# An fp32 feed-forward, the causal mask as rows of the score product, and two head groups of the values product in one tile

## What was changed

The mask rows now serve the transposed scores too: where the diagonal block is computed, all 128 partitions of the stack are used, so that exponentials above the diagonal come out as zero, and POOL's masking is gone. The rows themselves are built differently (a tree of splits in place of groups of four). For it, each 256-column score product becomes two of 128 columns. The values products of two head groups add up in one 32-column tile: the second group's weights are shifted by nine columns, and the rest of the tile's columns are zero or belong to columns that are not read. So a batch takes one copy, four transposes and one normalisation. In the feed-forward the bf16 parts are gone, with all the work of splitting them; each product is one fp32 product over the pair's 512 columns.

```diff
-        HS = PX[:, 3:5, :].rearrange("p m (n t) -> p (m n) t", n=2)
-        HP = [PX[:, m:m + 3, :].rearrange("p m t -> p (m t)").bitcast(BF16)
-              .rearrange("p (n i t) -> p n i t", n=NF, i=3) for m in (0, 7)]
+        HS = [PX[:, m:m + 2, :].rearrange("p m (n t) -> p (m n) t", n=2) for m in (3, 0)]
         O2 = PX[:, 5, :].rearrange("p (s t) -> p s t", s=2)
         OUT = PX[:, 6, :].rearrange("p (s t) -> p s t", s=2)
-        OT = sb("OT", [P, 4, L])
-        RL = sb("RL", [P, T, H])
+        OT = sb("OT", [P, 2, L])
+        RL = sb("RL", [P, T * H // 2, 2])
...
-                        m = mm(out[:, i * L:(i + 1) * L], KS[s][0:KST, h, 0:P], QS[s][0:KST, h, :],
+                        mm(out[:, i * L:i * L + P], KS[s][:, h, 0:P], QS[s][:, h, 0:P], start=True, stop=True)
+                        m = mm(out[:, i * L + P:(i + 1) * L], KS[s][0:KST, h, 0:P], QS[s][0:KST, h, P:L],
                                start=True, stop=True)
                 else:
                     for i in range(4):
                         h = 8 * half + 4 * (w - 4) + i
-                        m = mm(out[:, i * P:(i + 1) * P], KS[s][0:KST, h, P:L], QS[s][0:KST, h, P:L],
+                        m = mm(out[:, i * P:(i + 1) * P], KS[s][:, h, P:L], QS[s][:, h, P:L],
                                start=True, stop=True)
                 m.then_inc(st_psum, 1)
-            def pv(b, half, g):
...
-                    m = pe.transpose(POUT[:, g * P:(g + 1) * P], OT[:, g, t * P:(t + 1) * P], ID[:, :])
+            def values(b, t, half, g, j):
+                at = 64 * (4 * half + j) + (32 - D - 1) * g
+                return VA[b % 4][:, t, :, :].rearrange("p h c -> p (h c)")[:, at:at + 32]
+            def pv(b, half):
+                pe.wait_ge(exp_done, 12 * b + 6 * half + 6)
+                if half == 0:
+                    wait(pe, x1_ready, b)
+                    pe.wait_ge(v_ready, b + 1)
+                px, cols = 6 * (b % 2) + 3 * half, half * L
+                for g in range(2):
+                    for j in range(4):
+                        mm(POUT[32 * j:32 * j + 32, cols:cols + L], values(b, 0, half, g, j),
+                           PX[:, px + g, j * L:(j + 1) * L], start=(g == 0), stop=False, skip_group_check=True)
+                    for j in range(4):
+                        m = mm(POUT[32 * j:32 * j + 32, cols + P:cols + L], values(b, 1, half, g, j),
+                               PX[:, px + 2, (4 * g + j) * P:(4 * g + j + 1) * P], start=False, stop=(g == 1),
+                               skip_group_check=True)
+                m.then_inc(o_psum, 1)
+            def turn_out(b):
+                pe.wait_ge(o_sb, b + 1)
+                for t in range(T):
+                    for half in range(2):
+                        at = t * L + half * P
+                        m = pe.transpose(POUT[:, at:at + P], OT[:, half, t * P:(t + 1) * P], ID[:, :])
                 m.then_inc(tr_psum, 1)
             def turn_heads(b):
-                pe.wait_ge(norm_done, 2 * b + 2)
+                pe.wait_ge(norm_done, b + 1)
                 for t in range(T):
...
             for s in range(B - 1):
                 front, tail = s + 3 < B, s > 0
                 for tick in range(12):
-                    if tick == 6 and tail:
-                        turn_out(s - 1, 1)
                     if tick == 7:
                         turn_max(s + 1, 0)
+                    if tick == 6 and tail:
+                        turn_heads(s - 1)
                     if tick == 8 and tail:
-                        turn_heads(s - 1)
-                    if tick == 10 and tail:
                         out_product(s - 1)
                     if tick == 10 and front:
...
                     if tick == 1:
                         turn_max(s, 1)
+                    if tick == 1 and tail:
+                        pv(s - 1, 1)
                     if tick == 3 and front:
                         y_product(s + 3)
-                    if tick == 3 and tail:
-                        pv(s - 1, 1, 0)
-                        pv(s - 1, 1, 1)
-                    if tick == 5 and tail:
-                        turn_out(s - 1, 0)
+                    if tick == 4 and tail:
+                        turn_out(s - 1)
                     if tick == 5 and front:
                         qk_product(s + 3)
                     scores(s, tick)
-                pv(s, 0, 0)
-                pv(s, 0, 1)
+                pv(s, 0)
...
                     pe.wait_ge(wb_ready, N_WB)
                     pe.wait_ge(m_sb, 2 * B)
                 else:
-                    pe.wait_ge(o2_parts, 5 * (p - 1) + 2)
+                    pe.wait_ge(o2_ready, 2 * p)
                 pe.wait_ge(x1_ready, 2 * p + 2)
                 for i in range(2):
                     b = 2 * p + i
...
             def h_product(p, n):
                 if p == 0 and n == 0:
-                    pe.wait_ge(sign_ready, 3)
+                    pe.wait_ge(sign_ready, 2)
                     pe.wait_ge(wb_ready, N_WB)
                 if p == 0 and n == 1:
                     pe.wait_ge(exp_done, 12 * B)
-                pe.wait_ge(o2_parts, 5 * (p + 1))
...
-                m.then_inc(h_psum, 1)
+                pe.wait_ge(o2_ready, 2 * (p + 1))
+                wait(pe, h_sb, NF * (p - 1) + n + 1 if p else 0)
+                mm(PH[n][:, :], SG1F[:, n * P:(n + 1) * P], O2[:, p % 2, :], start=True, stop=True) \
+                    .then_inc(h_psum, 1)
             def last_f_products():
-                pe.wait_ge(h_sb, 2 * NF * LAST + NF)
+                pe.wait_ge(h_sb, NF * (LAST + 1))
                 for i in range(2):
                     pe.wait_ge(f_scaled, LAST - 1 + i)
                     for n in range(NF):
                         m = mm(PF[(LAST + i) % 2][:, 0:L], SG2F[:, n * P:(n + 1) * P],
-                               HS[:, n, i * L:(i + 1) * L], start=(n == 0), stop=(n == NF - 1))
+                               HS[LAST % 2][:, n, i * L:(i + 1) * L], start=(n == 0), stop=(n == NF - 1))
                     m.then_inc(f_psum, 1)
             def f_product(p, n):
                 if n == 0:
                     wait(pe, f_scaled, p - 1)
-                if n % 2 == 0:
...
-                           start=(n == 0 and i == 0), stop=(n == NF - 1 and i == 2))
+                pe.wait_ge(h_sb, NF * p + n + 1)
+                m = mm(PF[p % 2][:, :], SG2F[:, n * P:(n + 1) * P], HS[p % 2][:, n, :],
+                       start=(n == 0), stop=(n == NF - 1))
                 if n == NF - 1:
                     m.then_inc(f_psum, 1)
...
             scores(B - 1, 0)
             decode_weights()
-            pv(B - 2, 1, 0)
+            pv(B - 2, 1)
             turn_max(B - 1, 1)
             scores(B - 1, 1)
-            pv(B - 2, 1, 1)
             scores(B - 1, 2)
             o2_product(0)
-            turn_out(B - 2, 0)
+            turn_out(B - 2)
             for n in range(3, 6):
                 scores(B - 1, n)
-            turn_out(B - 2, 1)
+            turn_heads(B - 2)
             scores(B - 1, 6)
             scores(B - 1, 7)
-            turn_heads(B - 2)
+            out_product(B - 2)
             scores(B - 1, 8)
             scores(B - 1, 9)
-            out_product(B - 2)
             scores(B - 1, 10)
             o2_product(1)
-            pv(B - 1, 0, 0)
+            pv(B - 1, 0)
             scores(B - 1, 11)
-            pv(B - 1, 0, 1)
             h_product(0, 0)
             h_product(0, 1)
             o2_product(2)
-            pv(B - 1, 1, 0)
+            pv(B - 1, 1)
             h_product(0, 2)
             h_product(0, 3)
+            turn_out(B - 1)
             h_product(1, 0)
-            pv(B - 1, 1, 1)
-            turn_out(B - 1, 0)
             h_product(1, 1)
+            turn_heads(B - 1)
+            f_product(0, 0)
+            f_product(0, 1)
+            out_product(B - 1)
             h_product(1, 2)
-            f_product(0, 0)
-            turn_out(B - 1, 1)
-            turn_heads(B - 1)
-            f_product(0, 1)
             h_product(1, 3)
-            out_product(B - 1)
             f_product(0, 2)
             f_product(0, 3)
-            h_product(2, 0)
             o2_product(3)
-            for n in range(1, 4):
+            for n in range(4):
                 h_product(2, n)
             for n in range(4):
                 f_product(1, n)
...
-            def take_out(b, half):
-                act.wait_ge(o_psum, 2 * b + half + 1)
-                wait(act, tr_psum, 2 * b)
-                nc.scalar.activation(OT[:, 2 * half:2 * half + 2, :].rearrange("p g t -> p (g t)"),
-                                     POUT[:, :], ACT.Copy).then_inc(o_sb, 1)
+            def take_out(b):
+                act.wait_ge(o_psum, 2 * b + 2)
+                wait(act, tr_psum, b)
+                nc.scalar.activation(OT[:, :, :].rearrange("p g t -> p (g t)"), POUT[:, :], ACT.Copy) \
+                    .then_inc(o_sb, 1)
...
```

(190 more changed lines are left out.)

52 lines of the change are left out of this document (5 added, 47 removed).

## The computation

```python
y = clip(einsum('blc,oc->blo', x * styles, weight) * dcoefs + bias)       # conditioning
q, k, v = heads(y @ Wq.T + bq), heads(y @ Wk.T + bk), heads(y @ Wv.T + bv)
q, k = rope(q), rope(k)
att = einsum('bhqd,bhkd->bhqk', q, k) / sqrt(8)
att = softmax(where(tril, att, -inf))
x = x + merge(einsum('bhqk,bhkd->bhqd', att, v)) @ Wo.T + bo
o2 = einsum('bsd,bde->bse', x, weight_b) + bias_b                          # weights decoded per batch
h = gelu(einsum('bsd,hd->bsh', o2, alpha1 * sign(w1)) + b1, approximate=False)
x = x + einsum('bsh,dh->bsd', h, alpha2 * sign(w2)) + b2
```

## The kernel as it stood

| what | value |
|---|---|
| time, median of 3 | 213.89 us (211.5 to 214.08) |
| profiled execution's own time | 213.34 us |
| its span | 211.6 us |
| busy: PE, DVE, ACT, POOL | 162.9, 163.6, 120.9, 102.6 us |
| mean granted clock of PE | 0.87 |
| POOL masking (L887), 48 instructions | 42.2 us |
| ACT copies of POUT (L705), 16 | 9.6 us |
| PE wide score products (L424), 128 | 26.0 us |
| PE narrow score products (L429), 128 | 14.6 us |
| ACT Gelu (L811), table load included, 21 records of that form | 14.8 us |
| start of the last batch's first hidden product | 169.65 us |
| last fp32 products (L578), from 204.47 | 3.73 us |

### One profiled run, no edit

The page is one execution under the profiler, slowest core; times in us unless marked ns, Lnnn a source line. Parts: engine busy times, 40 slices in busy tenths (PEclk is TensorE's granted clock), DMA queues, the critical chain, the costliest instruction groups (busy, mean ns, idle before and its releaser), DMA issues.

```text
span 211.6 us, 4133 instructions
## 1 busy us (share of the span) xinstructions
PE 162.9 (77%) x1503; PEld 110.4 (52%) x1506; DVE 163.6 (77%) x261; ACT 120.9 (57%) x240; POOL 102.6 (48%) x108
## 2 busy tenths in 40 slices
PE   2383459697999599599599599859799797198793
PEld 1131235385667478487377477646677443153252
DVE  1284698976967997997986986994965967979973
ACT  2533415865558467566565657644647599489150
POOL 6030590515934672772782772371433329938800
PEclk9998555967679799889979969996999999889699
DMA  4999597055217127035134433600000000000022
GB/s 98 392 312 210 144 205 150 5 150 102 76 29 152 29 74 155 5 99 132 28 104 84 76 89 65 150 1 5 0 5 3 0 3 0 0 3 2 0 99 99
DMA packets 13379, 17.63 MB, mean 83 GB/s; under 512 B 1639, under 2 KB 11223, under 8 KB 12421
## 3 DMA queue, kind: packets, MB, share of 16 engines
q1 hardware_dynamic: 13359, 17.37, 32.7%
HBM read 10.56 MB, written 5.37 MB: 75 GB/s over the span
## 4 chain that ended last, share of the span: by engine, by line
PE 47%; DVE 28%; ACT 8%; DMA 7%; issue 4%; POOL 3%; SPq 1%; ACTq 0%; DVEq 0%
PE POUT L445 8%; DVE MX L984 6%; PE PSM L392 6%; PE PST L424 6%; DVE RS L969 5%; PE PSM L390 4%; POOL RC L864 3%; PE POUT L449 3%; PE PST L429 3%; ACT PX L811 3%; DMA parts<-PARTS 3%; DMA KS<-parts 2%; DMA X<-xT 2%; PE PIN L373 2%; DVE PX L1103 2%
## 5 line engine op out<-in xcount | busy, mean ns | idle before, releaser
L984 DVE TENSOR_REDUCE MX<-PSM 128x2 f32<-128x512 f32 (+1 forms) x96 | 61.9, 683 | 13.3 <-PE PSM L392 13.0
L887 POOL TENSOR_SCALAR_AFFINE_SELECT PX<-PX 128x512 f32<-128x512 f32 (+1 forms) x48 | 42.2, 888 | 50.9 <-ACT PX L698 50.9
L698 ACT ACTIVATE PX<-PST 128x512 f32<-128x512 f32 x96 | 52.3, 595 | 9.2 <-PE PST L429 4.9
L392 PE MATMUL PSM<-KS,QS 128*128 128x128 bf16 x256 | 38.6, 241 | 2.6 <-DMA KS<-parts 2.2
L390 PE MATMUL PSM<-KS,QS 65*128 65x128 bf16 x128 | 24.7, 246 | 12.0 <-DVE MX L984 12.0
L392 PEld LDWEIGHTS PSM<-KS,QS 128*128 128x128 bf16 x256 | 23.6, 108 | 7.5 <-DMA KS<-parts 2.9
L424 PE MATMUL PST<-QS,KS 65*128 65x256 bf16 x128 | 26.0, 289 | 0.5 <-DMA QS<-NM 0.5
L969 DVE TENSOR_TENSOR RS<-QK,ROPE 64x512 f32<-64x512 f32 x16 | 21.5, 1344 | 5.4 <-ACT QK L676 5.0
L445 PE MATMUL POUT<-PX,VA 128*32 128x256 f32 x256 | 22.3, 424 | 1.3 <-DVE X L1011 1.3
L390 PEld LDWEIGHTS PSM<-KS,QS 65*128 65x128 bf16 x128 | 14.0, 111 | 16.7 <-DVE MX L984 14.4
L864 POOL TENSOR_TENSOR RC<-QK,ROPE 128x512 f32<-128x512 f32 x8 | 12.1, 1512 | 21.4 <-ACT QK L676 21.4
(11 more groups left out here) (101 smaller groups left out, 312.1 us busy)
## 6 DMA issues: line engine op xcount, KB each, us to landing
parts<-PARTS SPq DMA_DIRECT2D x32, 128.0 KB, 2.0
KS<-parts SPq DMA_DIRECT2D x8, 256.0 KB
QS<-parts SPq DMA_DIRECT2D x8, 256.0 KB
QS<-parts SPq DMA_DIRECT2D x8, 128.0 KB
KS<-parts SPq DMA_DIRECT2D x8, 128.0 KB
PX<-wdec SPq DMA_DIRECT2D x1, 967.5 KB, 7.0
X<-xT SPq DMA_DIRECT2D x1, 768.0 KB, 9.4
outT<-PX SPq DMA_DIRECT2D x3, 256.0 KB, 2.4
```

The source lines that it names most:

```text
L392: m = mm(out[:, at:at + P], QS[s][:, h, q], KS[s][:, h, q], start=True, stop=True)
L698: nc.scalar.activation(PX[:, 6 * (b % 2) + u // 2, 512 * (u % 2):512 * (u % 2) + 512], PST[(12 * b + u) % 3][:, :], ACT.Exp, scale=float(D ...
L887: pool.affine_select(out=v, in_=v, compare_op=ALU.is_ge, fill=0.0, base=0, pattern=[[0, n], [1, P]], channel_multiplier=-1).then_inc(mask_ ...
L984: v.tensor_reduce(MX[:, b % 2, t, h0:h0 + nh], PSM[(12 * b + n) % 3][:, :].rearrange("p (h k) -> p h k", h=nh), AX.X, ALU.max) \
```

## Measured

New time over old: 0.926, so faster.

The kernel takes 197.65 us (median; 196.26 to 198.28) against 213.84 us before in the same comparison: a ratio of 0.926, with a 95% interval of 0.917 to 0.934. The profiled execution took 198.28 us, its span 196.1 us.

What follows compares the result with a forecast made beforehand. Prediction: PE and DVE pace each other through the batches, then the feed-forward is a chain across engines; 213.9 - 3 (batches) - 3.8 (split) - 5 (feed-forward) = about 202 us, range 195.5 to 207.5.

Steps and rivals of the forecast that it cites:

- 3 us from the batches: Steady batches: mask rows, fewer transposes and fewer hand-overs of POUT, less PE's extra score products, net 0.5 us a batch.
- 3.8 us from the missing split: Ahead of the first hidden product: DVE's three-way split, 163.28 to 167.06 us, leaves the path, about 3.8 us.
- 5 us from the feed-forward: From 169.65 to about 208.2 us: PE's work rises to about 33 us nearly without gaps, so 38.6 us shrink by about 5.
- The price of a product: Feed-forward: an fp32 product of 512 columns takes 0.86 to 1.03 us, replacing three bf16 products of 0.69 us.
- the 5 to 9 us that the prediction added: Feed-forward: twenty-eight fp32 products, each replacing three bf16 ones, add 5 to 9 us of PE work.
- 0.8 us a batch for 16 more score products: Steady batches: sixteen 256-column score products become thirty-two of 128 columns, costing PE an estimated 0.8 us a batch.
- the wait that the prediction named: Steady batches: POOL's masking, 42.2 us busy in all, stands between the exponential and the values product; mask rows remove it.
- neither PE nor DVE waits long: Steady batches: PE and DVE pace each other at about 16.7 us a batch, and neither waits long.
- 0.6 us of transposes, a copy and shorter hand-overs: Steady batches: four transposes instead of eight return 0.6 of 1.2 us; ACT loses a copy of about 0.6 us.

## Afterwards

### Why the prediction was right, and where its sum was off

The forecast was 202 us with a range of 195.5 to 207.5, by 3 us from the batches, 3.8 us from the missing split and 5 us from the feed-forward. The kernel took 197.65 us. The direction and the range held; two of the three terms were off, and the gain of the batches came by another way than the one that was forecast, so that part of the hit is luck.

**The main cause.** Two parts of the change made it: the feed-forward in fp32, and the mask as rows of the score product. With the fp32 feed-forward alone the kernel took 208.41 us, 0.970 of the time before; with the mask rows added and the values products left as they were, 195.29 us or 0.907. Merging two head groups, in the order in which it was done, took some of that back: the whole change takes 197.65 us or 0.926, and the intervals of the two don't meet. In the other order, feed-forward and merging gave 203.35 us or 0.940, and the mask rows took it to 0.926 (here the intervals just touch). So by the ratios the feed-forward is worth about 6 us; the mask rows are worth 13 us beside unmerged values and about 3 us beside merged ones; and the merging as it was ordered gains about 6 us while POOL masks, of which 2.6 us lie behind the seventh batch, and loses about 4 us when POOL does not.

**The feed-forward: mechanism right, size about right.** The prediction said that PE would pay for the fp32 products and win by standing still less: about -5 us from first hidden product to last fp32 products. That stretch went from 34.8 to 28.6 us, -6.2 us; with the fp32 feed-forward alone it was 31.0 us, so -3.8 us are its own, and the other 2.4 us came only with the merged values. The price of a product was right: an fp32 product of 512 columns takes 0.86 us in this trace, and twelve bf16 ones took 2.75 us, 0.69 us for the three that it replaces. PE stood 4.40 us in one wait for the normalised heads before, and not at all there after; its idle time in the stretch fell from 7.9 us to nothing. Its busy time rose by 1.6 us (27.0 to 28.6), not by the 5 to 9 us that the prediction added. The granted clock there was 0.90 before and 1.00 after; how much of the difference that makes was not taken apart. The Trainium skill, page "FP8 and Floating Point Precision", section "TensorE Precision Notes", states that a true fp32 product makes four passes through the array. The trace agrees: 0.86 us is close to four times 2.75 / 12 = 0.23 us for one bf16 product of the same width.

**The start of the feed-forward: too large.** The prediction took 3.8 us for the split of o2 (the feed-forward's first product, cut in bf16 parts) that stood on the chain before the first hidden product. From the first decoding product (the product that decodes the feed-forward's weights, right behind the seventh of the eight batches) to the first hidden product the time fell only from 14.2 to 12.4 us, -1.8 us. With the split gone, PE's timeline shows the last batch's scores and values products right up to the first hidden product, with PE busy for 11.6 of the 12.4 us: they set its start now.

**The batches: the failed term.** The forecast was 0.5 us a batch, 3 us in all; measured were 1.2 us a steady batch (16.7 to 15.5 us) and 7.3 us up to the first decoding product. Three steps were wrong.

First, PE was charged 0.8 us a batch for 16 more score products, from sums of the records' durations, which overlap. At full clock PE's busy time in a batch was 12.7 us with the wide products and 12.8 us with the narrow ones, all else alike: 0.1 us.

Second, POOL's masking was seen as a delay between the exponential and the values product. In the kernel before PE never waited for POOL in a steady batch. What went with its masking there was a longer DVE. Take the kernel with the fp32 feed-forward alone, and the same with the mask rows added, both at full clock: without the masking a batch's two rope terms (DVE's part of the rotation of Q and K) took 2.17 us in place of 2.95 and the split of the maxima 0.35 in place of 0.72; DVE's busy time fell from 13.8 to 12.7 us, PE's wait behind the rope terms from 2.50 to 1.69 us, and the batch from 15.63 to 14.52 us, 1.1 us like DVE. (This is read from the two traces; masking on a tile that nobody reads was tried with merged values only, where in its trace it made DVE and the batch 0.55 us longer.) The reduction of the maxima from PSUM stayed at 0.68 us. The Trainium skill, page "GPSIMD Engine Reference", section "1. Specifications", states that POOL's SBUF interfaces are shared with DVE, with contention for instructions that have two SBUF inputs. The traces agree: the rope terms, with two SBUF inputs, shrank and the reduction from PSUM did not.

With merged values, in the order in which that was done, PE waits earlier, for ACT's copy. There masking on a tile that nobody reads showed no cost in the times (197.68 us or 0.919, against 197.65 us or 0.926). The real masking, with the wide score products, made the batch 17.0 us long in place of 15.5 and the ratio 0.940. There the wait that the prediction named does appear: PE stands 0.74 us behind POOL ahead of a values product, and ACT gets its next scores only after 2.2 us. What the wide score products add to that was not tried apart.

Third, the prediction held that neither PE nor DVE waits long, and left the granted clock out as a gain. In the kernel before PE stood 2.50 us in one piece in each steady batch, behind the rope terms, and the clock then fell to 0.50, the lower of the two levels, for some 3 us. In the timeline of PE and in stretches of 1 us of the kernel before (columns as in the batches above: length, busy times of PE, PE's weight loads, DVE, ACT and POOL, granted clock, DMA share, GB/s):

```profile
104.67 0.23 PE L390 MATMUL PSM<-KS,QS 65*128 65x128 bf16 x1 [2.50 <-DVE MX L984]
```

```profile
103.40:104.40 1.00, 0.00 (x0) 0.00 (x0) 0.97 (x2) 0.00 (x0) 0.99 (x1) 1.00 0.02 4
104.40:105.40 1.00, 0.72 (x7) 0.70 (x8) 1.00 (x3) 0.15 (x1) 0.00 (x0) 0.91 0.02 4
105.40:106.40 1.00, 1.00 (x5) 0.83 (x4) 1.00 (x3) 1.00 (x3) 0.44 (x1) 0.50 0.00 0
106.40:107.40 1.00, 1.00 (x10) 0.93 (x10) 1.00 (x3) 0.83 (x2) 0.91 (x2) 0.50 0.49 142
107.40:108.40 1.00, 1.00 (x12) 0.99 (x10) 0.82 (x3) 0.56 (x1) 0.92 (x2) 0.50 0.41 128
108.40:109.40 1.00, 1.00 (x23) 0.62 (x24) 0.93 (x3) 0.64 (x2) 1.00 (x2) 0.88 0.49 139
```

What that costs is shown by three batches with the same instructions in one run, that of the fp32 feed-forward alone, each with such a wait: 15.63 us where the clock stayed at 1.00, 16.69 us at a mean of 0.90 and 18.08 us at 0.81. A mean of 0.90 costs 1.1 us a batch. Set beside the 15.5 us after the change, this is the main cause in the steady batches: of the 1.2 us that a batch gained, 1.1 us are the clock, and what the mask rows gave at full clock the merging took back (15.6, 14.5 and 15.5 us with the fp32 feed-forward alone, the mask rows added, and the values merged). After the change PE's waits in these batches are 1.2 us and less, and the clock stays at 1.00. Over the first four steady batches of each trace the clock fell at such a wait, or within about 1.5 us behind it, in seven of eight with a wait of 2.50 us (the kernel before, and the fp32 feed-forward alone), in four of eight with one of 1.5 to 1.7 us (values unmerged, or the merged steps later), and in one of twelve with none above 1.2 us (the whole change, and it with either masking on POOL). So shorter waits went with fewer falls; no run changed the waits and nothing else. The Trainium skill, page "TensorE: Matmul & The Clock Gate", section "Part 1: The HAM clock gate (the "warmup" mystery)", states that PE runs at 2.4 or 1.2 GHz by how busy it has been; the traces agree, at 1.00 and 0.50. Why one wait is followed by the fall and another of the same length is not, no run here shows.

**Merging was counted as a gain, and in the steady batch it was none.** The prediction booked 0.6 us of transposes, a copy and shorter hand-overs. The transposes did shrink (1.2 to 0.7 us a batch), and from the first decoding product to the end the kernel with merged values takes 48.0 us, without 50.6 us. But at full clock the batch with merged values takes 15.5 us, without 14.5 us. The steps on POUT (the PSUM bank that carries values, transposes and output product in turn) had been put one or two ticks, or twelfths of a batch, earlier too, so that PE stands 1.2 us a batch behind ACT's copy and 0.4 us behind the copied heads. With these steps put back to later ticks a batch took 15.0 us and the kernel 195.16 us, a ratio of 0.903: no different from unmerged values (0.907), since the end that merging shortens makes up for the longer batch. What the other 0.5 us of a batch hangs on was not tried.

### What to carry to other kernels

Read what an engine costs its neighbour, not only who waits for it: an operation that no one waits for can lengthen another engine's instructions, and comparing the same instruction's duration with and without it shows the price. Where PE's granted clock is below 1.00 in a steady stretch, look for the longest single wait before the fall: here the clock was 1.1 of the 1.2 us that a batch gained, and shorter waits went with fewer falls, though not without exception. And when a change shortens a chain and moves its steps earlier at once, count the two apart; a step that is put where its input is not ready yet makes its engine stand, here PE for 1.2 us a batch.

### What the hardware showed beyond that

Sixteen more weight loads and score products a batch cost PE 0.1 us of busy time at full clock (12.7 to 12.8 us), where two of 128 columns stand for one of 256. And the same stream of instructions, with the same 2.50 us wait in each batch, ran at mean clocks of 0.81, 1.00 and 0.90 in three successive batches of the kernel with the fp32 feed-forward alone, a spread of 2.45 us.
